# Graph attention layer on eight cores: two hidden-state subtractions moved ahead of the x1 norm in one slot, and a fused scale-and-add in the last group

## Chip, cores and metric

One Trainium2 chip, all 8 of its cores. Each core computes an eighth of the graphs with all of the weights; the cores exchange nothing. The metric is the device time of the slowest core in microseconds, as a median of several executions.

## What is computed

`x` is 128 graphs x 128 nodes x 384, `adj` is an additive attention bias of 128x128 for each graph. Everything is float32.

```python
q, k, v = split_heads(x @ wq + bq), split_heads(x @ wk + bk), split_heads(x @ wv + bv)   # 8 heads of 48
attn = softmax(q @ k.T * 48 ** -0.5 + adj)
x1 = rmsnorm(x + (attn @ v) @ wo + bo, alpha1, gamma1)
x2 = rmsnorm(x1 + silu(x1 @ w1 + b1) @ w2 + b2, alpha2, gamma2)      # hidden width 1536
out = layernorm(x + x2)
# rmsnorm(x, alpha, gamma) = alpha * x / sqrt(mean(x*x) + 1e-6) + gamma
```

## The kernel before, in words

A core has 16 graphs, taken in 8 groups of 2 (the index `b`, 0 or 1, is the graph within a group). Every matmul operand is split into a high part and a low part (`_hi`, `_lo`), and each product is three matmul passes (lo x hi, hi x lo, hi x hi). The high part is written by ScalarE (ACT), the low part, a subtraction, by VectorE (DVE) or GpSimd (POOL).

The program is a hand-written software pipeline. It runs in slots t = 0 to 11; each engine has its own `slot_program(t)`, and engines meet only at semaphores. In slot t four groups are in work: group t is projected to q, k, v; group t-1 (`g_scores`) gets its scores and softmax; group t-2 (`g_attn`) its context, output product and first norm (`x1`); group t-3 (`g_ff`) its feed-forward and second norm; group t-4 (`g_out`) is finished and stored. `groups` is 8 and `last` is 7. So slot 8 is the last with scores (of group 7): it has `g_attn` 6, `g_ff` 5 and `g_out` 4, and no projection. Slot 9 begins with the context of group 7. Slot 10 holds the feed-forward of group 7, the last.

The feed-forward of a group has 6 steps m. `up(g, m)` (L542) is a product into PSUM; ACT makes `h_raw` by Silu and `h_hi` from it (L908, L913); DVE makes `h_lo` in `hidden_lo(g, m)` (L1134); `down(g, m, b)` (L740) multiplies h by w2 and accumulates in `ps_rows`. In slot 8 PE's order is up 0 to 3, up 4, down 0, up 5, down 1, then down 2 and down 3 for both graphs (24 matmuls), the transposes of `x1` of group 6 (L577), and down 4 and 5 (24 matmuls). Then comes slot 9 with `context(7, 0)` and `context(7, 1)` (L595, L599), which multiply v by the transposed probabilities of group 7.

These transposed probabilities are made in two steps: DVE transposes 32x32 blocks (`transpose_blocks`, L1074), and `move_blocks(g)` on the SyncE queue (SP) then stores each graph's blocks to DRAM (L371) and loads them back in another order, four DMAs of 128 KB for each graph (L376). The SP queue is in order, and a DMA whose semaphore isn't there yet keeps all behind it. In slot 8 it holds, in this order: the load of `x_in` for group 7, the load of `x_last` for group 5, `store_y(4)` (L384), which waits for `y_ready` of both graphs of group 4, and `move_blocks(7)`.

In slot 8 DVE does, from `hidden_lo(5, 0)` on: the last normalisation of the probabilities, `norm1(6, 0)` (L1125, L1129), `hidden_lo(5, 1)`, `transpose_blocks(7, 1)`, `norm1(6, 1)`, `layer_norm(4, 1)` (L1162; it sets the `y_ready` that `store_y(4)` waits for), and `hidden_lo(5, 2)` to `(5, 5)`.

POOL waits in each slot for `h_lo[1]` and then adds b2 to `x1` (L517), bo to `x_in` (L480) and gamma2 to `x_last` (L527), each 128x768. It also makes the inverse roots of the norms (L460, L463).

The second norm and the layer norm of a graph: `residual2` (L1143) makes y = ps_rows + x1, ACT sums its squares (L883), POOL makes `inv_rms2`, DVE makes y * inv_rms2 * alpha2 (L1148) and adds `x_last` (L1154), takes the statistics (L1156, L1158), POOL makes `inv_std`, and DVE writes the result (L1162). In slot 10 this is the end of the program, for graph 0 and then for graph 1.

Of the kernel before, what the change touches and what calls it, by code (L numbers as in the profile page):

```python
# [53 lines left out]
def build_layer(nc, x, xT_in, adj, wq, wk, wv, wo, w1, w2, cols, row_values, out):  # L54
# [15 lines left out]
    with ctx:  # L70
# [164 lines left out]
        def live(g):  # L235
            return 0 <= g < groups

        def through(g, each=1):

            return (g + 1) * each  # L240
# [26 lines left out]
        def qk_bank(t, n):  # L267
# [3 lines left out]
            later = ps_work[0], ps_work[1], ps_att[1]  # L271
            return (first_slots[t] if t < len(first_slots) else later)[n][:, 0:2 * toks]

        def down_lag(g):


            return DOWN_LAG if live(g + LAG_FF) else UP_BANKS
# [162 lines left out]
        def _(pool):  # L440
# [60 lines left out]
            def slot_program(t):  # L501
                g_scores, g_attn, g_ff, g_out = t - LAG_SCORES, t - LAG_ATTN, t - LAG_FF, t - LAG_FF - 1
                if live(g_out) and g_out < last:
                    rms2_root(g_out, 1)
                if live(g_attn):
                    for b in range(PAIR):
                        rms1_root(g_attn, b)
                if t == 3:
                    for i in range(1, kd):
                        hidden_weight_lo(i)  # L510
                if live(g_out) and g_out < last:
                    std_root(g_out, 1)
                if live(g_ff):

                    pool.wait_ge(h_lo[1], through(g_ff))
                    pool.wait_ge(x1T_done, through(g_ff))
                    pool.tensor_tensor(x1[:, g_ff % 2], x1[:, g_ff % 2], row(B2),  # L517
                                       ALU.add).then_inc(x1_b2_ready, 1)
                if t >= 2 and live(t + 1):
                    transposed_x_lo(t + 1)  # L520
                if g_scores >= 1 and live(g_scores):
                    bias_residual(g_scores)
                if t == 2:
                    hidden_weight_lo(0)
                if live(g_ff):
                    pool.wait_ge(x_last_loaded, through(g_ff, 16))
                    pool.tensor_tensor(x_last[:], x_last[:], row(GAMMA2),  # L527
                                       ALU.add).then_inc(x_last_biased, 1)
                    for b in range(PAIR) if g_ff == last else range(1):
                        rms2_root(g_ff, b)  # L530
                        std_root(g_ff, b)
# [487 lines left out]
        def _(dve):  # L1019
# [117 lines left out]
            def residual2(g, b):  # L1137
                if b == 0:
                    dve.wait_ge(x1_b2_ready, through(g))
                    if live(g - 1):  # L1140
# [2 lines left out]
                dve.tensor_tensor(y[:, b, :], ps_rows[b][:, 0:d], x1[:, g % 2, b, :],  # L1143
                                  ALU.add).then_inc(res2_ready[b], 1)

            def norm2_and_stats(g, b):
                dve.wait_ge(rms2_ready[b], through(g))
                dve.scalar_tensor_tensor(out=y[:, b, :], in0=y[:, b, :], scalar=inv_rms2[:, b:b + 1],  # L1148
                                         in1=rows[:, ALPHA2, :], op0=ALU.mult,
                                         op1=ALU.mult).then_inc(y_scaled[b], 1)  # L1150
                dve.wait_ge(y_scaled[b], through(g))
                if b == 0:
                    dve.wait_ge(x_last_biased, through(g))
                dve.tensor_tensor(y[:, b, :], y[:, b, :], x_last[:, b, :], ALU.add).then_inc(y_summed[b], 1)  # L1154
                dve.wait_ge(y_summed[b], through(g))
                dve.bn_stats(stats[:, b, :], y[:, b, :]).then_inc(stats_ready[b], 1)  # L1156
                dve.wait_ge(stats_ready[b], through(g))
                dve.bn_aggr(mean_var[:, b, :], stats[:, b, :]).then_inc(var_ready[b], 1)  # L1158
# [25 lines left out]
            def slot_program(t):  # L1184
                g_scores, g_attn, g_ff, g_out = t - LAG_SCORES, t - LAG_ATTN, t - LAG_FF, t - LAG_FF - 1
                whole = slice(None)
                if t == 0:
                    first_x_lo()
                    for c in range(kd):
                        scaled_weight_lo(c)  # L1190
                    for c in range(kd):
                        weight_lo(wk_s, wk_raw, (whole, whole, chunk(c)), wk_hi, c + 1, wk_lo)
                    dve.wait_ge(cols_loaded, 16)
                    dve.tensor_scalar(bq_col, bq_col, scale, None, ALU.mult).then_inc(bq_scaled, 1)
                    for kb in range(kd):
                        weight_lo(wv_s, wv_raw, (whole, kb), wv_hi, kb + 1, wv_lo)
                    dve.wait_ge(bq_scaled, 1)
                    for n in range(3):
                        queries_keys_lo(t, n)
                    for b in range(PAIR):  # L1200
                        values_out(t, b)
                    weight_lo(wo_s, wo_raw, (whole,), wo_hi, 1, wo_lo)
                    weight_lo(w1_s, w1_raw, (whole, 0), w1_hi, 1, w1_lo)
                if t == 1:
                    first_scores()
                if live(g_out) and g_out < last:
                    residual2(g_out, 1)
                if live(g_attn):
                    for b in slot_contexts(g_attn):
                        context_lo(g_attn, b)  # L1210
                if g_attn == 0:
                    dve.wait_ge(rows_loaded, 16 * (len(ROW_NAMES) - 1))
                for b in range(PAIR):
                    if live(g_scores) and t > 1:
                        bias_and_max(g_scores, b)
                    if t == 2:
                        residual1(g_attn, b)
                if live(g_attn) and t > 2:
                    for b in range(PAIR):
                        residual1(g_attn, b)  # L1220
                if live(g_out) and g_out < last:
                    layer_norm(g_out, 0)
                if live(g_scores) and t > 1:
                    for half in range(2):
                        normalise(g_scores, 0, half)
                if live(t) and t > 2:
                    queries_keys_lo(t, 0)
                if live(g_out) and g_out < last:
                    norm2_and_stats(g_out, 1)
                if live(t) and t > 2:  # L1230
                    queries_keys_lo(t, 1)
                if live(g_scores) and not blocks_by_pe(g_scores):
                    transpose_blocks(g_scores, 0)
                if t == 2:
                    for b in range(PAIR):
                        norm1(g_attn, b)
                if live(g_scores) and t > 1:
                    normalise(g_scores, 1, 0)
                if live(t) and t > 2:
                    queries_keys_lo(t, 2)  # L1240
                if t == 2:
                    normalise(g_scores, 1, 1)
                    transposed_x1_lo(g_attn)
                if live(t) and t >= 2:
                    for b in range(PAIR):
                        values_out(t, b)
                if live(g_ff):
                    hidden_lo(g_ff, 0)
                if live(g_scores) and t > 2:
                    normalise(g_scores, 1, 1)  # L1250
                if live(g_attn) and t > 2:
                    norm1(g_attn, 0)
                if live(g_ff):
                    for m in range(1, steps):
                        hidden_lo(g_ff, m)
                        if m == 1:
                            if live(g_scores) and not blocks_by_pe(g_scores):
                                transpose_blocks(g_scores, 1)
                            if live(g_attn):
                                norm1(g_attn, 1)  # L1260
                            if live(g_out) and g_out < last:
                                layer_norm(g_out, 1)
                if live(g_attn) and t > 2:
                    transposed_x1_lo(g_attn)
                if t == 2:
                    for b in range(PAIR):
                        context_lo(g_scores, b)
                if live(g_ff):
                    residual2(g_ff, 0)
                    norm2_and_stats(g_ff, 0)  # L1270
                    if g_ff == last:
                        residual2(g_ff, 1)
                        layer_norm(g_ff, 0)
                        norm2_and_stats(g_ff, 1)
                        layer_norm(g_ff, 1)
# [50 lines left out]
```

## Time and profile before

| | |
|---|---|
| time, median of 3 executions | 384.99 us (384.95 to 386.52) |
| the profiled execution | 383.49 us |
| its spans, cores 0 to 7 | 380.2, 381.6, 381.7, 380.3, 380.3, 379.5, 380.5, 379.6 us |
| granted TensorE clock, cores 0 to 7 | 0.991, 0.988, 0.987, 0.991, 0.996, 0.994, 0.994, 0.991 |
| PE busy on core 2 (the slowest) | 364.1 us, 95% |
| DVE, ACT, POOL busy on core 2 | 250.1, 210.4, 124.9 us |
| chain that ended last | PE 83%, DVE 6%, ACT 4%, DMA 3% |

PE is the engine that the others serve, so the time moves where PE waits, where its clock is down, and at the two ends of the program where it has no work. The chain that ended last is followed back from the last instruction, at each step to what released it. Busy time is no measure for a single edit here.

### The profile page before, as it was taken

Reading aid. Unit: us, or ns where it says so; the run is one execution under the profiler, and the core shown is the slowest. Engines: PE = TensorE matmul, PEld = TensorE weight load, DVE = VectorE, ACT = ScalarE, POOL = GpSimd, SP = SyncE. Lnnn points to the kernel's source line nnn. Section 1 sums busy time; section 2 is a strip of 40 time slices with the busy share of each in tenths; the row PEclk is TensorE's granted clock in tenths of the full one; section 3 lists DMA queues with packets and bytes.
Section 4 is the critical chain, followed back from the end, with each engine's and each line's share of the span. In section 5 each row is a group of like instructions: output and inputs, shape, how many; then the busy total and the mean of one; then the engine's idle time right before and its main releaser. Section 6 shows DMA issues by size and latency. Waiting matters only on the chain.

```text
span 381.7 us, 7903 instructions; the slowest of 8 cores (379.5 to 381.7 us)
## 1 busy us (share of the span) xinstructions
PE 364.1 (95%) x3147; PEld 356.7 (93%) x3147; DVE 250.1 (66%) x435; ACT 210.4 (55%) x576; POOL 124.9 (33%) x140
## 2 busy tenths in 40 slices
PE   6889989999999999999999999999999899999991
PEld 6889988999999999999999999999999899999991
DVE  3467897595389725985379814989269934765725
ACT  4546877983458534764539444674529712733720
POOL 1134054842613143301623124216021802332502
PEclk9989999999999999999999999999999989999998
DMA  6987239338003480154503381130803071110201
GB/s 171 241 248 237 43 77 288 100 55 245 8 15 102 102 223 3 58 125 156 107 2 110 72 237 27 52 82 10 250 11 82 3 238 26 44 41 2 82 2 41
DMA packets 27093, 38.34 MB, mean 100 GB/s; under 512 B 2864, under 2 KB 23472, under 8 KB 27056
## 3 DMA queue, kind: packets, MB, share of 16 engines
q1 hardware_dynamic: 27056, 37.83, 36.1%
q8 instruction: 25, 0.41, 0.5%
q14 instruction: 12, 0.10, 0.1%
HBM read 25.24 MB, written 9.44 MB: 91 GB/s over the span
## 4 chain that ended last, share of the span: by engine, by line
PE 83%; DVE 6%; ACT 4%; DMA 3%; SPq 2%; issue 1%; POOL 1%; POOLq 0%; ACTq 0%; DVEq 0%
PE ps_work L542 27%; PE ps_rows L740 24%; PE ps_rows L542 14%; PE ps_att L542 7%; PE ps_att L627 5%; DMA xT_early<-in_xT 3%; ACT probs L855 2%; PE ps_work L595 2%; PE ps_work L599 1%; PE ps_att L577 1%; SPq L394 1%; PE ps_att L563 1%; DVE x L1129 1%; ACT squares L883 1%; DVE y L1162 1%
## 5 line engine op out<-in xcount | busy, mean ns | idle before, releaser
L1134 DVE TENSOR_TENSOR h_lo<-h_raw,h_hi 128x512 fp32r<-128x512 f32 x48 | 35.5, 750 | 54.0 <-ACT h_hi L913 54.0
L740 PE MATMUL ps_rows<-w_s_hi,h_lo 128*128 128x384 f32 x192 | 65.9, 343 | 1.9 <-DVE h_lo L1134 1.9
L740 PE MATMUL ps_rows<-w_s_hi,h_hi 128*128 128x384 f32 x192 | 65.3, 340 | 0.0
L740 PE MATMUL ps_rows<-w_s_lo,h_hi 128*128 128x384 f32 x192 | 65.2, 340 | 0.0
L542 PE MATMUL ps_work<-x1T_hi,w_s_lo 128*128 128x256 f32 x228 | 64.5, 283 | 0.0
L542 PE MATMUL ps_work<-x1T_lo,w_s_hi 128*128 128x256 f32 x228 | 64.4, 283 | 0.0
L542 PE MATMUL ps_work<-x1T_hi,w_s_hi 128*128 128x256 f32 x228 | 63.9, 280 | 0.0
L908 ACT ACTIVATE h_raw<-ps_work,cols_s 128x256 f32<-128x256 f32 x76 | 31.9, 471 | 54.1 <-PE ps_work L542 51.6
L855 ACT ACTIVATE probs<-probs,neg_max 128x128 f32<-128x128 f32 x128 | 49.6, 391 | 17.9 <-DVE neg_max L1059 17.9
L542 PEld LDWEIGHTS ps_work<-x1T_hi,w_s_hi 128*128 128x128 f32 x228 | 43.3, 190 | 0.0
L460 POOL TENSOR_SCALAR mean_sq<-sum_sq 128x1 f32<-128x1 f32 x32 | 9.4, 295 | 103.1 <-ACT squares L883 54.9
L542 PEld LDWEIGHTS ps_work<-x1T_lo,w_s_hi 128*128 128x128 f32 x228 | 42.8, 188 | 0.0
L542 PEld LDWEIGHTS ps_work<-x1T_hi,w_s_lo 128*128 128x128 f32 x228 | 42.7, 187 | 0.0
L740 PEld LDWEIGHTS ps_rows<-w_s_hi,h_lo 128*128 128x128 f32 x192 | 36.7, 191 | 2.2 <-DVE h_lo L1134 2.2
L740 PEld LDWEIGHTS ps_rows<-w_s_lo,h_hi 128*128 128x128 f32 x192 | 36.7, 191 | 0.0
L740 PEld LDWEIGHTS ps_rows<-w_s_hi,h_hi 128*128 128x128 f32 x192 | 36.6, 191 | 0.0
L913 ACT ACTIVATE h_hi<-h_raw 128x512 fp32r<-128x512 f32 x48 | 30.4, 633 | 1.5
L517 POOL TENSOR_TENSOR x<-x,rows 128x768 f32<-128x768 f32 x8 | 15.3, 1908 | 43.8 <-DVE h_lo L1134 43.8
L883 ACT ACTIVATE squares<-y 128x384 bf16<-128x384 f32 x16 | 8.4, 524 | 38.1 <-DVE y L1143 38.1
L1067 DVE TENSOR_TENSOR probs<-probs,row_inv 128x512 f32<-128x512 f32 x32 | 24.4, 761 | 1.1
L455 POOL TENSOR_TENSOR xT_lo<-xT_raw,xT_hi 128x768 fp32r<-128x768 f32 x6 | 11.0, 1840 | 41.7 <-ACT xT_hi L831 41.7
L855 ACT ACTIVATION_READ_ACCUMULATOR probs<-probs,neg_max 128x1 f32 x128 | 24.3, 190 | 0.0
(176 smaller groups left out, 942.3 us busy)
## 6 DMA issues: line engine op xcount, KB each, us to landing
probs_blocks<-probs SPq DMA_DIRECT2D x12, 512.0 KB, 4.1
probs<-probs_blocks SPq DMA_DIRECT2D x48, 128.0 KB, 3.8
w_s_raw<-in_w SPq DMA_DIRECT2D x6, 768.0 KB, 10.6
x_in<-in_x SPq DMA_DIRECT2D x8, 384.0 KB, 3.3
x_last<-in_x SPq DMA_DIRECT2D x8, 384.0 KB, 3.2
xT_raw<-in_xT SPq DMA_DIRECT2D x7, 384.0 KB, 4.0
qk_last<-qk_flat SPq DMA_DIRECT2D x42, 64.0 KB, 2.4
out<-y SPq DMA_DIRECT2D x7, 384.0 KB, 2.7
```

Of the source, the lines that this page charges most:

```text
L455: pool.tensor_tensor(xT[LO][:], xT_raw[:], xT[HI][:].bitcast(F32), ALU.subtract).then_inc(xT_lo, 1)
L460: pool.tensor_scalar(shifted[:, b:b + 1], source, times, eps, ALU.mult, ALU.add).then_inc(s_shifted[b], 1)
L517: pool.tensor_tensor(x1[:, g_ff % 2], x1[:, g_ff % 2], row(B2), ALU.add).then_inc(x1_b2_ready, 1)
L542: mm = pe.matmul(ps_out, stationary(sta), moving(mov), start=(i == 0), stop=(i == n - 1))
L627: mm = pe.matmul(ps_att[b][:, at:at + P], queries, keys, start=(n == 0), stop=(n == len(PASSES) - 1))
L740: mm = pe.matmul(ps_rows[b][:, 0:d], h[sta][:, m % H_RING, at:at + P], w2_s[mov][:, 2 * m + j], start=(m == 0 and j == 0 and i == 0), stop ...
L855: e = act.activation(by_head(g, b)[:, head], by_head(g, b)[:, head], ACT.Exp, bias=neg_max[:, b, head:head + 1], accum_out=row_sum[:, b, h ...
L883: act.activation(squares[:], y[:, b, :], ACT.Square, accum_out=sum_sq2[:, b:b + 1]).then_inc(sq2_ready[b], 1)
L908: e = act.activation(h_raw[:, m % H_RING, j * toks:(j + 1) * toks], up_bank(g, m)[:, j * toks:(j + 1) * toks], ACT.Silu, bias=b1_col[:, 2 ...
L913: act.activation(h[HI][:, m % H_RING], h_raw[:, m % H_RING], ACT.Copy).then_inc(h_hi[m], 1)
L1067: dve.tensor_tensor(by_head(g, b)[:, heads], by_head(g, b)[:, heads], row_inv[:, b, heads].unsqueeze(2).unsqueeze(3).to_broadcast([P, 4, Q ...
L1134: dve.tensor_tensor(h[LO][:, m % H_RING], h_raw[:, m % H_RING], h[HI][:, m % H_RING].bitcast(F32), ALU.subtract).then_inc(h_lo[m], 1)
```

## The change

In slot 8 alone, `norm1(6, 1)` and `layer_norm(4, 1)` move on DVE from behind `hidden_lo(5, 1)` to behind `hidden_lo(5, 3)`; POOL's add of b2 in this slot waits for `h_lo[3]` in place of `h_lo[1]`. For the last group DVE multiplies y by alpha2 as soon as y is there, into x1's buffer, and later one instruction multiplies this by `inv_rms2` and adds `x_last`.

```diff
+        def lo_first(t):
+
+            return 3 if t == groups else 1
...
-                    pool.wait_ge(h_lo[1], through(g_ff))
+                    pool.wait_ge(h_lo[lo_first(t)], through(g_ff))
                     pool.wait_ge(x1T_done, through(g_ff))
...
+            def last_alpha2(b):
+
+                dve.wait_ge(res2_ready[b], through(last))
+                dve.tensor_tensor(x1[:, last % 2, b, :], y[:, b, :], rows[:, ALPHA2, :],
+                                  ALU.mult).then_inc(y_scaled[b], 1)
...
             def norm2_and_stats(g, b):
                 dve.wait_ge(rms2_ready[b], through(g))
+                if g < last:
...
                 dve.wait_ge(y_scaled[b], through(g))
...
+                if g < last:
+                    dve.tensor_tensor(y[:, b, :], y[:, b, :], x_last[:, b, :], ALU.add).then_inc(y_summed[b], 1)
+                else:
+                    dve.scalar_tensor_tensor(out=y[:, b, :], in0=x1[:, g % 2, b, :], scalar=inv_rms2[:, b:b + 1],
+                                             in1=x_last[:, b, :], op0=ALU.mult,
+                                             op1=ALU.add).then_inc(y_summed[b], 1)
...
                         hidden_lo(g_ff, m)
-                        if m == 1:
-                            if live(g_scores) and not blocks_by_pe(g_scores):
-                                transpose_blocks(g_scores, 1)
+                        if m == 1 and live(g_scores) and not blocks_by_pe(g_scores):
+                            transpose_blocks(g_scores, 1)
+                        if m == lo_first(t):
                             if live(g_attn):
                                 norm1(g_attn, 1)
                             if live(g_out) and g_out < last:
...
                     residual2(g_ff, 0)
+                    if g_ff == last:
+                        last_alpha2(0)
                     norm2_and_stats(g_ff, 0)
                     if g_ff == last:
                         residual2(g_ff, 1)
+                        last_alpha2(1)
                         layer_norm(g_ff, 0)
```

DVE's order in slot 8, from the second `hidden_lo` on. `x_85` is x1; L1074 is the block transpose of group 7, L1125 and L1129 are the first norm of group 6, L1162 the layer norm of group 4. Before:

```order
L1134 TENSOR_TENSOR h_lo<-h_raw,h_hi 128x512
L1074 STREAM_TRANSPOSE probs<-probs 128x1024
L1125 SCALAR_TENSOR_TENSOR x_85<-x_85,inv_rms_102,rows 128x384
L1129 TENSOR_TENSOR x_85<-x_85,rows 128x384
L1162 TENSOR_SCALAR y<-y,mean_var,inv_std 128x384
L1134 TENSOR_TENSOR h_lo<-h_raw,h_hi 128x512 x4
```

The same place in the changed kernel, whose lines are numbered 4 higher here and 16 higher for the layer norm:

```order
L1138 TENSOR_TENSOR h_lo<-h_raw,h_hi 128x512
L1078 STREAM_TRANSPOSE probs<-probs 128x1024
L1138 TENSOR_TENSOR h_lo<-h_raw,h_hi 128x512 x2
L1129 SCALAR_TENSOR_TENSOR x_85<-x_85,inv_rms_102,rows 128x384
L1133 TENSOR_TENSOR x_85<-x_85,rows 128x384
L1178 TENSOR_SCALAR y<-y,mean_var,inv_std 128x384
L1138 TENSOR_TENSOR h_lo<-h_raw,h_hi 128x512 x2
```

Two of the four late subtractions stand ahead of the three instructions of the norms; the block transpose keeps its place.

DVE's last instructions, the second norm of group 7, graph 0 and then graph 1. Before:

```order
L1143 TENSOR_TENSOR y<-ps_rows,x_85 128x384
L1148 SCALAR_TENSOR_TENSOR y<-y,inv_rms_103,rows 128x384
L1154 TENSOR_TENSOR y<-y,x_last 128x384
L1156 BN_STATS stats<-y 128x6
L1158 BN_AGGR mean_var<-stats 128x2
L1143 TENSOR_TENSOR y<-ps_rows,x_85 128x384
L1162 TENSOR_SCALAR y<-y,mean_var,inv_std 128x384
L1148 SCALAR_TENSOR_TENSOR y<-y,inv_rms_103,rows 128x384
L1154 TENSOR_TENSOR y<-y,x_last 128x384
```

The same place in the changed kernel:

```order
L1147 TENSOR_TENSOR y<-ps_rows,x_85 128x384
L1153 TENSOR_TENSOR x_85<-y,rows 128x384
L1168 SCALAR_TENSOR_TENSOR y<-x_85,inv_rms_103,x_last 128x384
L1172 BN_STATS stats<-y 128x6
L1174 BN_AGGR mean_var<-stats 128x2
L1147 TENSOR_TENSOR y<-ps_rows,x_85 128x384
L1153 TENSOR_TENSOR x_85<-y,rows 128x384
L1178 TENSOR_SCALAR y<-y,mean_var,inv_std 128x384
L1168 SCALAR_TENSOR_TENSOR y<-x_85,inv_rms_103,x_last 128x384
```

The number of instructions is the same. One of the two that stood between the inverse root and the statistics now stands right behind the residual; for graph 1 the layer norm of graph 0 comes behind it.

## Rows read from the trace of the kernel before

**Rows 1.** Spans and granted TensorE clock of the cores, the two slowest.

```profile
core 1: 381.6 us, clock 0.988
core 2: 381.7 us, clock 0.987
```

**Rows 2.** Who waited, PE from 250 us on, the same on every core: us, times, longest.

```profile
PE ps_rows L740 <- DVE h_lo L1134: 1.9, 1, 1.9
```

**Rows 3.** The same view on core 4, its other row.

```profile
PE ps_work L595 <- DMA probs<-probs_blocks: 1.9, 2, 1.7
```

**Rows 4.** Chain that ended last, core 4, slots 8 and 9: start us, us, what.

```profile
301.50 1.91 DVE y L1162
...
303.47 0.38 SPq L384
...
303.98 3.64 DMA probs_blocks<-probs
...
311.12 5.09 DMA probs<-probs_blocks
...
316.25 0.65 PE ps_work L595 x16
```

**Rows 5.** The same chain on core 1.

```profile
303.70 1.91 DVE y L1162
...
317.56 0.65 PE ps_work L595 x16
```

**Rows 6.** The same stretch of the chain on core 2.

```profile
303.43 1.89 DVE y L1162
...
305.98 6.02 PE ps_rows L740 x24
...
312.65 4.16 PE ps_rows L740 x24
...
317.83 0.44 PE ps_work L595 x16
```

**Rows 7.** Timeline of ACT on core 2, slot 8, the fourth h_hi: start, us.

```profile
299.76 0.63 ACT L913 ACTIVATE h_hi<-h_raw 128x512 fp32r<-128x512 f32 x1
```

**Rows 8.** Timeline of DVE on core 2, slot 8.

```profile
300.05 1.27 DVE L1125 SCALAR_TENSOR_TENSOR x<-x,inv_rms,rows 128x384 f32<-128x384 f32 x1
...
305.25 2.48 DVE L1134 TENSOR_TENSOR h_lo<-h_raw,h_hi 128x512 fp32r<-128x512 f32 x4
```

**Rows 9.** Timeline of POOL on core 2, slot 8, its third big addition.

```profile
302.97 2.14 POOL L527 TENSOR_TENSOR x_last<-x_last,rows 128x768 f32<-128x768 f32 x1
```

**Rows 10.** Timeline of DVE on core 2, slot 9: the same norms directly behind a subtraction.

```profile
332.82 0.61 DVE L1125 SCALAR_TENSOR_TENSOR x<-x,inv_rms,rows 128x384 f32<-128x384 f32 x1
...
335.48 2.00 DVE L1162 TENSOR_SCALAR y<-y,mean_var,inv_std 128x384 f32<-128x384 f32 x1
```

**Rows 11.** Timeline of DVE on core 2, slot 10: two subtractions beside POOL's additions.

```profile
357.15 4.20 DVE L1134 TENSOR_TENSOR h_lo<-h_raw,h_hi 128x512 fp32r<-128x512 f32 x2 [0.31 <-ACT h_hi L913]
```

**Rows 12.** Core 2: PE by stretch (us, busy, granted clock, DMA), and one early wait.

```profile
308.00:310.00 2.00, 2.00 (x8) 0.50 1.00 395
...
20.00:25.00 5.00, 4.72 (x19) 0.66 0.78 239
...
PE ps_rows L542 <- DVE v_rest L1111: 2.4, 1, 2.4
```

**Rows 13.** Timeline of DVE and PE on core 2 at the end of the program.

```profile
371.78 0.62 DVE L1148 SCALAR_TENSOR_TENSOR y<-y,inv_rms,rows 128x384 f32<-128x384 f32 x1 [1.60 <-POOL inv_rms L463]
...
373.32 0.34 PE L740 MATMUL ps_rows<-w_s_hi,h_hi 128*128 128x384 f32 x1
...
375.95 0.62 DVE L1148 SCALAR_TENSOR_TENSOR y<-y,inv_rms,rows 128x384 f32<-128x384 f32 x1 [0.72 <-POOL inv_rms L463]
376.61 0.56 DVE L1154 TENSOR_TENSOR y<-y,x_last 128x384 f32<-128x384 f32 x1
377.20 0.56 DVE L1156 BATCH_NORM_STATS2 stats<-y 128x6 f32<-128x384 f32 x1
```

More of the change, by code:

```diff
@@ L1144, in residual2 @@
                                   ALU.add).then_inc(res2_ready[b], 1)
+            def last_alpha2(b):
+                dve.wait_ge(res2_ready[b], through(last))
+                dve.tensor_tensor(x1[:, last % 2, b, :], y[:, b, :], rows[:, ALPHA2, :],
+                                  ALU.mult).then_inc(y_scaled[b], 1)
             def norm2_and_stats(g, b):
                 dve.wait_ge(rms2_ready[b], through(g))
-                dve.scalar_tensor_tensor(out=y[:, b, :], in0=y[:, b, :], scalar=inv_rms2[:, b:b + 1],
-                                         in1=rows[:, ALPHA2, :], op0=ALU.mult,
-                                         op1=ALU.mult).then_inc(y_scaled[b], 1)
+                if g < last:
+                    dve.scalar_tensor_tensor(out=y[:, b, :], in0=y[:, b, :], scalar=inv_rms2[:, b:b + 1],
+                                             in1=rows[:, ALPHA2, :], op0=ALU.mult,
+                                             op1=ALU.mult).then_inc(y_scaled[b], 1)
                 dve.wait_ge(y_scaled[b], through(g))
@@ L1153, in norm2_and_stats @@
                     dve.wait_ge(x_last_biased, through(g))
-                dve.tensor_tensor(y[:, b, :], y[:, b, :], x_last[:, b, :], ALU.add).then_inc(y_summed[b], 1)
+                if g < last:
[4 more added lines that the diff above has]
+                                             op1=ALU.add).then_inc(y_summed[b], 1)
                 dve.wait_ge(y_summed[b], through(g))
```

## The prediction, as put on record before the changed kernel was run

> **What bounds the kernel now.** I first read the spans: cores 1 and 2 are the slowest, 0.1 us apart, and both lost some TensorE clock [rows 1]. So an edit counts only as far as it moves these two. Then I asked for PE's waits. From slot 8 on there is one on every core: 1.9 us, for `h_lo` [rows 2]. It is the wait at which the first half of the change aims: `hidden_lo(5, 2)` stands behind three norm instructions on DVE. The reader should then look at the same stretch on another core. Core 4 has behind that wait 1.9 us more, for the probabilities' blocks that come back from DRAM [rows 3]. There the chain that ended last doesn't pass through `h_lo` at all: it goes from the layer norm of group 4 (L1162) to SP's store of y, from there to the store of the blocks, to their loads, and to `context(7, 1)` at 316.25 us [rows 4]. Core 1 shows the same path [rows 5]. Core 2 shows the other: `h_lo` releases PE at 305.98 us, 24 matmuls take 6.02 us where the next 24 take 4.16, and the second context starts at 317.83 [rows 6]. The extra 1.86 us is TensorE's clock, which fell to its lower level (0.50, 1.2 GHz) right behind the wait [rows 12].
>
> So slot 8 has two nearly equal paths to one point, the start of `context(7, 1)`: PE's own work with its wait and slow stretch, and the layer norm with SP's queue behind it. From the end of the layer norm to that start it is 316.25 - 303.41 = 12.8 us on core 4, 317.56 - 305.61 = 12.0 on core 1, both bound by the loads [rows 4, 5]; on core 2 it is 317.83 - 305.32 = 12.5, bound by PE [rows 6]. The change shortens PE's path and lengthens the other.
>
> **The change, part by part.**
>
> *Two subtractions earlier.* `hidden_lo(5, 2)` now starts where the norm did, at 300.05 [rows 8]; the fourth `h_hi` is done at 300.39 [rows 7], before the second of them wants it. Four in a row took 2.48 us, with 0.69 for the last: 0.60 to 0.61 each [rows 8]. So both are done by 301.3, and PE, which came for `h_lo[2]` at 305.98 - 1.9 = 304.1 [rows 2, 6], doesn't wait. It runs its 24 matmuls in 4.2, the six transposes, and 24 matmuls, and comes to `context(7, 0)` at about 304.1 + 4.2 + 0.7 + 4.2 = 313.1 in place of 316.8. The transposes need x1 at 308.3, and `norm1(6, 1)` is through by about 304.
>
> *The two subtractions left behind.* `hidden_lo(5, 4)` now falls under POOL's third addition, which before ended at 305.1 [rows 9] and now moves with POOL's later start to about 307.8. A pair of them beside POOL took 4.20 us [rows 11]; from 305.9 that ends by 310.1 in the worst case, and about 308.8 if only the first is held. PE wants the first at 308.9 and the other 1 us later. I take no wait here; the bound is 0.3 us.
>
> *The layer norm later.* It moves behind two subtractions, +1.21 us. But POOL's big additions now start when the norms do, not 1 us ahead. Slot 9 shows that order: from the start of L1125 to the end of L1162 it is 335.48 + 2.00 - 332.82 = 4.66 us [rows 10], against 305.32 - 300.05 = 5.27 in slot 8 [rows 6, 8]. So the layer norm ends 1.21 - 0.61 = **0.6 us later**, at 305.9. Nothing in SP's queue has changed: `store_y(4)` still stands ahead of `move_blocks(7)` and waits for this layer norm, though the blocks themselves have long been transposed. The loads therefore come 0.6 us later, and `context(7, 1)` starts at 305.9 + 12.0 to 12.8 = 317.9 to 318.7 on core 2 (+0.1 to +0.9), and at +0.6 on core 1. I take +0.6 for the slowest core. Of the 3.7 us that PE gains, none is left: it stands idle from 313.1 until graph 0's blocks are there, some 2 to 3 us, does 1.0 us of work, and waits for graph 1's.
>
> *The clock.* Here the trace has no direct price. PE's wait of 1.9 us in slot 8 was followed by a stretch at the lower level on core 2 [rows 12] but not on core 4, whose mean clock is the highest of all (0.996); the early 2.4 us wait was followed by one too (0.66 over the five microseconds behind it) [rows 12]. The new idle time, in two pieces with light work between them, is longer than either, so I expect a fall. The lower bound is 0, where it comes so early that it passes while PE is waiting; the upper is 1.86, the whole of what core 2 paid. Before, that loss lay beside the loads and cost nearly nothing; now it would come behind them. I take **+1.1**, since the slow stretch should begin between the two waits or just behind the second, and only its second half be paid.
>
> *The last group.* Before, the step from L1154's start to the statistics' start is 377.20 - 376.61 = 0.59 us [rows 13]. The multiplication by alpha2 goes into the time in which DVE waited for the inverse root (1.60 us for graph 0, 0.72 for graph 1 [rows 13]), and the fused instruction takes the slot of the old L1148, 0.62 us. For graph 0 nothing is gained: PE's last matmul ends at 373.66 [rows 13], and graph 1's residual follows it at once before and after. For graph 1 the gain is 0.59 at most. The early multiplication (0.56) pushes the layer norm of graph 0 back by some 0.1, onto POOL's small operations for graph 1's root. I take **-0.5**, with bounds -0.6 and -0.3.
> By the Trainium skill ("VectorE: DVE Perf Modes", Rules for kernel authors) chained operations on this engine aren't worth fusing, and only their number counts. The number here stays two, so by that rule this term is 0 and the sum 0.5 higher; I go by the rows, since what counts is which of the two stands behind the wait.
>
> **Sum.** +0.6 (loads) + 1.1 (clock) - 0.5 (end) = +1.2 us. The profiled execution took 383.49, so 384.7; it was 1.5 below the median of the runs shown, and against that median the change gives 384.99 + 1.2 = **386.2 us**, +0.3%. About 0.5%, 1.9 us, is what a measurement can tell from no change: faster is below 383.1, slower above 386.9.
>
> **Rivals.**
>
> 1. *The same queue, no clock to pay.* The low stretch falls into the waiting, or doesn't come on cores 1 and 2. For it: core 4 waited 1.9 us twice in a short time [rows 2, 3] and its second context ran on at once. Then +0.6 - 0.5: 385.1.
> 2. *The same queue, the clock in full*, on the slowest core or on another that overtakes it: +0.6 + 1.86 - 0.5 = +2.0, up to +2.4 with the loads at 12.8: 387.0 to 387.4. For it: eight cores draw, and the slowest counts.
> 3. *Faster: PE's gain stays.* The blocks of group 7 are there when PE comes, at 313.1 and, for graph 1, 314.1. Then -1.9 (wait), -1.86 (clock) and -0.5 (end) leave 380.7. It needs the loads done within 314.1 - 305.9 = 8.2 us of the layer norm; the rows say 12.0 and 12.8 [rows 4, 5], and in rows 4 the last load is issued only 7.7 us behind it. Each microsecond by which the chain is shorter than 12 gives one back.
> The Trainium skill ("DMA: Bandwidth & Descriptors", Anatomy of one DMA) puts a DMA at about 2.0 us plus its bytes at 436 GB/s; an estimate from this page is 4.4 us for the store of 1 MB, 4.4 for the loads, and with SP's steps some 9.5 us for the chain, which would save about 2.5 us of the start of `context(7, 1)` and give a faster kernel. The measured chain is 2.5 to 3.3 us longer, and the measurement decides.
> 4. *The end gains nothing*, because POOL's root of graph 1 is held up by DVE: 386.7.
>
> **How the numbers follow.** Forecast 0.48, rival 1 0.22, rival 2 0.20, rival 3 0.05, rival 4 0.05. The likeliest case gives 386.2. The range takes the forecast, rivals 1 and 4, and most of rival 2. Low: no clock, loads +0.1, end -0.5, and 0.4 for the scatter of a median: 384.2. High: loads +0.9, end -0.3, clock 1.86, and a little: 387.6. Faster by over 0.5%: rival 3 and a little scatter, 0.07. Slower by over 0.5%: rival 2 and a quarter of the forecast, 0.30. The rest, 0.63, is within 0.5%.
>
> **What would show it.** In the profile after: no wait of PE for `h_lo` on any core; in its place, on all eight, a wait of L595 for the blocks of 3 to 4 us in two parts; the layer norm of slot 8 ending about 5.9 us after the first moved subtraction's start (before, 5.3 after L1125's), and SP's store of y right behind it; the clock down behind 316 us on most cores; at the end L1168 followed by the statistics, 0.6 us less between the last inverse root and the end. I would be wrong if PE found the blocks ready at `context(7, 0)`, if `h_lo[4]` held PE behind the transposes, or if the slowest core came out below 383.

## The result, and the profile after

The changed kernel takes 387.25 us (median of 19 executions), the kernel before 385.13 (19, taken beside it). The ratio is 1.0046, with a 95% interval of 1.0032 to 1.006: **slower by 0.46%**, or 1.8 us. Forecast were 386.2 us against 384.99, +0.3%, in a range of 384.2 to 387.6. One of the 19 executions, of 425 us with one die at a lower clock, is left out of the ratio, here as below. The profiled execution took 387.49 us, with a span of 385.7 on its slowest core, 5.

The spans and clocks of the changed kernel, core by core:

```profile
core 0: 382.9 us, clock 0.987
core 1: 383.1 us, clock 0.985
core 2: 382.8 us, clock 0.987
core 3: 382.6 us, clock 0.991
core 4: 384.7 us, clock 0.987
core 5: 385.7 us, clock 0.988
core 6: 382.5 us, clock 0.987
core 7: 382.6 us, clock 0.985
```

Before, six of the eight cores stood at 380.5 or less; now none is below 382.5. First look at who waits. PE's waits from 250 us on, core 5, against [rows 2, 3]:

```profile
PE ps_work L599 <- DMA probs<-probs_blocks: 5.1, 2, 3.9
```

The wait for `h_lo` is gone on all eight cores, and each waits for the blocks instead: 3.4, 4.3, 3.8, 4.4, 5.0, 5.1, 3.7 and 4.5 us on cores 0 to 7. What sets the end of that wait is in the chain that ended last (start us, us, what), core 5, as in [rows 4, 5]:

```profile
304.37 1.93 DVE y L1178
...
306.36 0.38 SPq L388
...
306.87 3.72 DMA probs_blocks<-probs
...
313.99 5.71 DMA probs<-probs_blocks
...
319.74 1.08 PE ps_work L599 x16
320.82 0.85 PE ps_work L603 x16
321.68 3.50 PE ps_att L546 x15
```

The reader should see two things: the layer norm of group 4 (L1178) releases SP, and SP's store of y stands ahead of the blocks; and each half of the second context takes longer (1.08 and 0.85 us, where core 1 before took 0.65 and 0.44). PE by stretch says why (us, busy, granted clock, DMA share, GB/s), core 5, beside [rows 12]:

```profile
314.00:316.00 2.00, 0.00 (x0) 1.00 1.01 250
316.00:318.00 2.00, 0.58 (x22) 1.00 1.05 200
318.00:320.00 2.00, 0.78 (x28) 0.59 0.18 35
320.00:322.00 2.00, 2.00 (x34) 0.50 0.04 8
322.00:324.00 2.00, 2.00 (x11) 0.50 0.00 0
324.00:330.00 6.00, 6.00 (x41) 0.90 0.00 0
```

The clock goes to its lower level (0.50, 1.2 GHz) in the second wait and stays there through more than 5 us of the work behind it. On cores 0, 2, 4 and 6 the low stretch was as long as here. On cores 1, 3 and 7 it was half as long, as on core 1:

```profile
316.00:318.00 2.00, 1.47 (x32) 0.75 0.51 123
318.00:320.00 2.00, 1.30 (x28) 0.50 0.00 0
320.00:322.00 2.00, 2.00 (x28) 0.90 0.03 8
```

DVE's timeline of slot 8 on core 5, beside [rows 8, 10]:

```profile
300.48 1.25 DVE L1138 TENSOR_TENSOR h_lo<-h_raw,h_hi 128x512 fp32r<-128x512 f32 x2
301.65 0.61 DVE L1129 SCALAR_TENSOR_TENSOR x<-x,inv_rms,rows 128x384 f32<-128x384 f32 x1
302.29 2.08 DVE L1133 TENSOR_TENSOR x<-x,rows 128x384 f32<-128x384 f32 x1
304.29 2.00 DVE L1178 TENSOR_SCALAR y<-y,mean_var,inv_std 128x384 f32<-128x384 f32 x1
306.21 2.92 DVE L1138 TENSOR_TENSOR h_lo<-h_raw,h_hi 128x512 fp32r<-128x512 f32 x2
```

And DVE at the end of the program, for graph 1, beside [rows 13]:

```profile
378.24 0.56 DVE L1147 TENSOR_TENSOR y<-ps_rows,x 128x384 f32<-128x384 f32 x1 [0.48 <-PE ps_rows L744]
378.84 0.56 DVE L1153 TENSOR_TENSOR x<-y,rows 128x384 f32<-128x384 f32 x1
379.31 0.47 DVE L1178 TENSOR_SCALAR y<-y,mean_var,inv_std 128x384 f32<-128x384 f32 x1
380.50 0.62 DVE L1168 SCALAR_TENSOR_TENSOR y<-x,inv_rms,x_last 128x384 f32<-128x384 f32 x1 [0.71 <-POOL inv_rms L467]
381.15 0.56 DVE L1172 BATCH_NORM_STATS2 stats<-y 128x6 f32<-128x384 f32 x1
```

**Three lengths carry the case**, and every experiment is read by them. They are read on each of the eight cores from the timelines of DVE and PE: A, from the end of the block transpose of graph 1 to the end of slot 8's layer norm; B, from there to the start of `context(7, 1)`; C, from there to the end of the span.

| kernel | A, us | B, us | C, us (mean) |
|---|---|---|---|
| before | 5.20 | 12.0 to 12.85 on the five cores that wait for the blocks, 12.3 on the others | 64.01 to 64.07 (64.05) |
| changed | 5.74 | 12.3 to 13.7 | 64.24 to 65.96 (65.16) |
| e1, end only | 5.20 | 12.05 to 13.9 | 63.43 to 63.50 (63.47) |
| e2, slot 8 only | 5.74 | 11.9 to 13.9 | 64.43 to 66.75 (65.40) |
| e3, layer norm ahead | 0.36 | PE doesn't wait | 63.41 to 63.56 (63.47) |
| e4, blocks ahead on SP | 5.74 | PE doesn't wait | 63.43 to 63.52 (63.46) |
| e5, before, blocks ahead | 5.20 | no wait for blocks | 64.03 to 64.11 (64.07) |
| e7, POOL early | 6.67 | 12.3 to 13.85 | 64.05 to 65.90 (65.30) |
| e8, PE kept busy | 5.74 | 12.2 to 13.2 | 63.40 to 63.62 (63.48) |

The three leave out when the block transpose ends. The change doesn't reach so far forward, and still this time scatters with the early waits of each core: 298.0 to 300.4 us over the eight cores before, 298.7 to 300.6 in the changed kernel. The slowest cores, 1 and 2 before and 5 now, are ones where it ended late.

### The profile page after: what moved, and what is told of

It is laid out like the page before. It is cut to its first block, busy times and chain, and to the rows that moved or that the text cites. A ratio compares the mean times of both kernels' runs of the same rounds, so it can differ in the third digit from the quotient of the medians.

```text
span 385.7 us, 7904 instructions; the slowest of 8 cores (382.5 to 385.7 us)
## 1 busy us (share of the span) xinstructions
PE 364.9 (95%) x3147; PEld 356.2 (92%) x3147; DVE 252.0 (65%) x435; ACT 210.6 (55%) x576; POOL 124.8 (32%) x140
## 4 chain that ended last, share of the span: by engine, by line
PE 80%; DVE 5%; DMA 5%; ACT 4%; SPq 2%; issue 1%; POOL 0%; POOLq 0%; ACTq 0%; DVEq 0%
PE ps_work L546 26%; PE ps_rows L744 22%; PE ps_rows L546 14%; PE ps_att L546 8%; PE ps_att L631 5%; DMA xT_early<-in_xT 3%; ACT probs L859 2%; PE ps_work L599 2%; DMA probs<-probs_blocks 1%; PE ps_work L603 1%; PE ps_att L581 1%; DMA probs_blocks<-probs 1%; SPq L398 1%; PE ps_att L567 1%; SPq L380 1%
## 5 line engine op out<-in xcount | busy, mean ns | idle before, releaser
L1138 DVE TENSOR_TENSOR h_lo<-h_raw,h_hi 128x512 fp32r<-128x512 f32 x48 | 37.1, 783 | 53.6 <-ACT h_hi L917 53.5
L1071 DVE TENSOR_TENSOR probs<-probs,row_inv 128x512 f32<-128x512 f32 x32 | 25.3, 789 | 1.1
L467 POOL TENSOR_TENSOR inv_rms<-mean_sq,neg_half 128x1 f32<-128x1 f32 x32 | 23.2, 725 | 2.7
```

The costliest lines, as they stand in the source:

```text
L467: pool.tensor_tensor(result[:, b:b + 1], shifted[:, b:b + 1], neg_half[:], ALU.pow).then_inc(s_result[b], 1)
L1071: dve.tensor_tensor(by_head(g, b)[:, heads], by_head(g, b)[:, heads], row_inv[:, b, heads].unsqueeze(2).unsqueeze(3).to_broadcast([P, 4, Q ...
L1138: dve.tensor_tensor(h[LO][:, m % H_RING], h_raw[:, m % H_RING], h[HI][:, m % H_RING].bitcast(F32), ALU.subtract).then_inc(h_lo[m], 1)
```

## Experiments

The theory: the moved layer norm holds SP's queue, the blocks come later than PE, and TensorE's clock falls in the waiting; the end gains for itself. All ratios are to the kernel before.

### e1 and e2: each half alone

e1 keeps the changed end and takes slot 8 back:

```diff
-            return 3 if t == groups else 1
+            return 1
```

> Only the fused end; slot 8 as before. My theory: the end's term is its own, -0.55 us (in the changed kernel the stretch from graph 1's last residual to the last layer norm is 5.12 us against 5.67), nothing in slot 8 moves: ratio to the kernel before 0.9986 (0.998 to 0.9995). Rival (fusing gives nothing): ratio 1.000, and the stretch from the last residual to the end of L1178 stays 5.7 us.

Measured: 383.54 us, ratio 0.9977 (0.9959 to 0.9995). C is 63.47 on all cores where it was 64.05: -0.58. The end of the program alone is a gain. The ratio lies just below the range that was expected (0.998 to 0.9995); 0.58 us would be 0.9985, which is inside its interval.

e2 keeps slot 8's part of the change and takes back `last_alpha2` and the fused instruction:

```diff
                     residual2(g_ff, 0)
-                    if g_ff == last:
-                        last_alpha2(0)
...
                         residual2(g_ff, 1)
-                        last_alpha2(1)
...
```

> Only the reordering of slot 8; the end as before. Theory (SP's queue behind the later layer norm, and the clock behind the loads): +2.3 us, the whole loss of the changed kernel and the 0.55 that the end gave back: ratio 1.006 (1.004 to 1.008), PE waits 3.4 to 5.1 us for the blocks on every core. Rival (the loss comes from the end, such as DVE against POOL there): ratio 1.000 to 0.995.

Measured: 386.62 us, ratio 1.0057 (1.0039 to 1.0075), with waits for the blocks of 2.8 to 4.7 us. The loss lies in slot 8 alone. The wait of one core fell short of the expected 3.4.

### e3 and e4: take the layer norm out of the way of the blocks, in two places

e3 is the changed kernel with the layer norm of slot 8 left ahead of the two moved subtractions:

```diff
+                        if t == groups and m == 1:
+                            layer_norm(g_out, 1)
                         if m == lo_first(t):
                             if live(g_attn):
                                 norm1(g_attn, 1)
-                            if live(g_out) and g_out < last:
+                            if t != groups and live(g_out) and g_out < last:
                                 layer_norm(g_out, 1)
```

> The changed kernel, but in slot 8 the layer norm of group 4 stays behind the first two subtractions, ahead of the two moved ones; only the x1 norm moves. Theory: SP's store of y and with it the store of the blocks start at about 300.6 instead of 305.9 (one layer norm, 0.4 us, behind the block transpose), the blocks are back near 313, PE waits for nothing of 0.5 us or more in slots 8 and 9 and its clock stays up: about 380.9 us, ratio 0.989 (0.987 to 0.992). Rival A (the loads are slow for themselves, whenever they start): PE still waits 3 us or more, ratio 1.002 or more. Rival B (the clock alone makes the loss): PE waits 2 us or more but no stretch is slow: ratio 0.999.

Measured: 379.36 us, ratio 0.9867 (0.9841 to 0.9893), just below the expected 0.987 to 0.992. On no core does PE wait between 250 us and the end. On core 1, the slowest, DVE shows the layer norm at 0.44 us where it took 2.00 beside POOL:

```profile
300.39 0.44 DVE L1178 TENSOR_SCALAR y<-y,mean_var,inv_std 128x384 f32<-128x384 f32 x1
300.75 1.28 DVE L1138 TENSOR_TENSOR h_lo<-h_raw,h_hi 128x512 fp32r<-128x512 f32 x2
```

and the chain that ended last holds only PE here:

```profile
309.23 4.16 PE ps_rows L744 x24
313.39 0.57 PE ps_work L599 x16
313.96 0.44 PE ps_work L603 x16
314.40 0.44 PE ps_work L599 x16
```

On every core the first context starts 12.9 us behind the end of the block transpose. The prediction has 13.0 for a PE that waits for nothing (313.1, where core 2's transpose ended at 300.1).

e4 leaves DVE as changed and turns round two entries of SP's queue:

```diff
+                if t == groups:
+                    move_blocks(g_scores)
+                    store_y(g_out)
-                if live(g_out):
+                elif live(g_out):
                     store_y(g_out)
-                if live(g_scores) and not blocks_by_pe(g_scores):
+                if t != groups and live(g_scores) and not blocks_by_pe(g_scores):
                     move_blocks(g_scores)
```

> The changed kernel, but in slot 8 SP moves the blocks before it stores y of group 4; DVE's order is the changed one. Theory: the layer norm is late (5.9 us after the moved subtractions begin) and costs nothing, since nothing is queued behind it that PE needs: as e3_norm_early, ratio 0.989 (0.987 to 0.993), perhaps 0.3 us worse, as the store of y now lands just when the next residual wants the buffer. Rival (what costs is the lateness of the layer norm for another reader, not SP's queue): ratio 1.003 or more, as the changed kernel.

Measured: 379.38 us, ratio 0.9865 (0.9838 to 0.9892), again just below what was expected, and the 0.3 us that was feared for the store of y isn't there. The layer norm is as late as in the changed kernel (A is 5.74), and it costs nothing. This separates the two: not the lateness of the layer norm, but what SP holds behind it. SP's queue on core 2:

```profile
294.64 6.01 SPq L375 DMA_DIRECT2D probs_blocks<-probs  x2
300.69 4.52 SPq L380 DMA_DIRECT2D probs<-probs_blocks  x8
306.09 0.40 SPq L388 DMA_DIRECT2D out<-y  x1
```

Graph 0's blocks now leave at 294.6, as soon as they are there. The store of y behind them delays nobody. Either version beats both kernels by over 1%.

### e5: the same turn of the queue, in the kernel before

The edit is e4's, on the kernel before.

> The kernel before (subtractions late, old end), with SP moving the blocks of group 7 before it stores y of group 4. Theory: the kernel before was held by two equal paths, so taking one away alone gives little: PE still waits 1.9 us for h_lo and loses clock behind it on about half of the cores; the waits for the blocks are gone on all. Ratio 0.998 (0.996 to 1.000), against 0.9865 when both are gone and the end is fused. Rival (SP's queue was the whole bound of the kernel before): ratio 0.990 or less.

Measured: 383.45 us, ratio 0.9974 (0.9954 to 0.9993). No core waits for the blocks; all eight still wait 1.9 us for `h_lo`, and on six of them the 24 matmuls behind it are slow. The chain on core 1:

```profile
304.09 0.61 DVE h_lo L1137
304.70 0.04 issue
304.74 6.00 PE ps_rows L743 x24
```

and on core 4, where the clock stayed at 1.00 from 300 to 325 us:

```profile
303.79 4.43 PE ps_rows L743 x24
```

So the kernel before had two paths of nearly one length. Each edit alone gives 0.3% or a loss; both together, with the end's gain, give 1.35%. The two moved subtractions are worth (1 - 0.9865) - (1 - 0.9974) - (1 - 0.9977) = 0.9% once the queue is out of the way, give or take 0.4 by the three intervals.

### e7: a larger dose of the same delay

```diff
-                    pool.wait_ge(h_lo[lo_first(t)], through(g_ff))
+                    pool.wait_ge(h_lo[1], through(g_ff))
```

> The changed kernel, but POOL's big additions in slot 8 start behind h_lo[1] as before, so they lie beside the two moved subtractions. Theory: DVE and POOL take turns, the layer norm ends some 0.8 us later than in the changed kernel, and the start of the second context and the end of the program move by the same 0.8 us: ratio to the kernel before 1.007 to 1.008 (changed kernel in the comparison with rounds: 1.0046). Rival (DVE's order of the norms isn't what sets the loads): as the changed kernel, 1.0046 or less.

Measured: 387.31 us, ratio 1.0085 (1.005 to 1.0121). A grows from 5.74 to 6.67 us on every core, +0.93. DVE on core 1 shows where: the two moved subtractions now stand beside POOL's additions.

```profile
299.15 3.65 DVE L1138 TENSOR_TENSOR h_lo<-h_raw,h_hi 128x512 fp32r<-128x512 f32 x2
302.73 2.19 DVE L1129 SCALAR_TENSOR_TENSOR x<-x,inv_rms,rows 128x384 f32<-128x384 f32 x1
304.95 0.56 DVE L1133 TENSOR_TENSOR x<-x,rows 128x384 f32<-128x384 f32 x1
305.43 0.47 DVE L1178 TENSOR_SCALAR y<-y,mean_var,inv_std 128x384 f32<-128x384 f32 x1
```

The profile shows the larger dose: `context(7, 1)` starts 19.50 us behind the end of the block transpose (A + B, mean of the cores), against 18.75 in the changed kernel and 18.46 in e2. The times don't settle it, as this interval overlaps that of the changed kernel (1.0032 to 1.006). Of the nine executions behind the ratio, six took 385.6 to 387.6 us, and three took 390.3 to 390.9, with two cores at a clock of 0.96 where the others have 0.98 to 0.99; without these three the ratio would be 1.0065. What POOL's later start is worth is thus shown as 0.93 us of the layer norm, and not as time.

### e8: the clock by itself

```diff
+            def keep_busy(n):
+                pe.wait_ge(silu_ready[2], through(last - 2))
+                for _ in range(n):
+                    pe.matmul(ps_att[1][:, 0:2 * P], w1_s[HI][:, 0, 0:P], w1_s[HI][:, 0, 0:2 * P], start=True, stop=True)
...
                     for b in slot_contexts(g_attn):
+                        if t == groups + 1:
+                            keep_busy(20 if b == 0 else 8)
                         context(g_attn, b)
```

> The changed kernel with added work that nobody reads: 20 matmuls of 256 columns on PE ahead of the first context of group 7 and 8 ahead of the second, into a bank that is free there, about 2.4 and 1.0 us, so inside PE's waits for the blocks. It separates the clock from the queue. Theory: the waits keep their ends (the second context starts where it did, 12 to 13.4 us behind the layer norm), the clock doesn't fall behind them, and the two contexts and the 36 matmuls behind run at full speed: 1.0 to 2.0 us better than the changed kernel, ratio to the kernel before 1.000 (0.998 to 1.002). Rival (no clock loss, only later loads): ratio 1.0046 or more, as the added work can only delay.

Measured: 383.93 us, ratio 0.9994 (0.9977 to 1.001). The kernel does more work than the changed one and is faster. B stays (12.2 to 13.2 us: the blocks are as late as ever), and C is 63.48 in place of 65.16. The clock on core 0 in the stretch where the changed kernel's was down:

```profile
314.00:316.00 2.00, 1.88 (x16) 1.00 1.08 214
316.00:318.00 2.00, 1.68 (x37) 1.00 0.57 110
318.00:320.00 2.00, 2.00 (x41) 1.00 0.00 0
```

So of the changed kernel's time 65.16 - 63.48 = 1.7 us is the clock (0.8 to 2.5, by core), and it can be had back while the blocks come as late as ever.

## Why the prediction held, and where it was off

*PE's wait for `h_lo` goes.* Right, on all eight cores. It was worth nothing in the changed kernel, since the other path was as long or longer; e5 and e4 together show that it is worth 0.9% without that path.

*The layer norm ends later and holds SP's queue.* Right in mechanism, shown by e3 and e4, which undo it in two different places with one result. Forecast +0.6 us; A grew by 0.54. The waits for the blocks came to 3.4 to 5.1 us, where 3 to 4 was named, and on core 7 in one piece.

*DVE and POOL.* That the norms go as in slot 9 was right: L1129 took 0.61 and L1178 2.00 us, and from the start of the one to the end of the other it was 4.64 us against the 4.66 of slot 9. The first of the subtractions left behind was held by POOL's last addition (2.92 us for the two), and PE didn't wait for it.

*The loads.* This term was sized too small: forecast +0.6, and A + B grew by 1.2 us in the mean of the cores (17.57 to 18.75). The bound was too tight. B was taken as 12.0 to 12.8 us from two cores of one execution; it reached 13.7 in the changed kernel and 13.9 in e1 and e2. On the slowest core it was 13.45, which alone makes 1.5 us against core 1 before. Of eight cores the slowest counts, so the upper end of the scatter belonged in the sum. The prediction's estimate from the Trainium skill ("DMA: Bandwidth & Descriptors", Anatomy of one DMA), 9.5 us for this chain, would have given a faster kernel (rival 3). That section's fit is for DMAs issued by GpSimd, and these are issued by SP; where PE waited for the blocks, B was never under 11.9 us. One reading was off as well: core 2's second context began at 317.64 us by the timeline, not 317.83, so its B was 12.3 and not 12.5. Core 2's +0.1 to +0.9 would have been +0.3 to +1.1, and the +0.6 stays.

*The clock.* This is the other mis-sized term: forecast +1.1 with an upper bound of 1.86, measured 1.7 in the mean and up to 2.5 (e8 against the changed kernel; 2.7 in e2 against before). The bound came from the one slow stretch of core 2 before. What failed is the assumption that there is only one such stretch: on core 5 the clock was down from the second wait until past 324 us, twice the length of core 2's before, and so it was on cores 0, 2, 4 and 6 (C of 65.14 to 65.96). The other three had a single stretch, in part beside the wait: core 3 paid 1.4 us (C of 64.87), cores 1 and 7 0.8 (64.31 and 64.24), near the forecast's own case. So rival 2, the clock in full, is the case that came about on the slowest cores, and its 387.0 is nearer to the measured 387.25 than the forecast's 386.2. The range held because it took in most of that rival, not because the terms were right.

*The end.* Forecast -0.5, measured -0.58 alone (e1) and, in the changed kernel, 5.12 us against 5.67 from the last residual to the last layer norm. By the Trainium skill ("VectorE: DVE Perf Modes", Rules for kernel authors), fusing chained operations for speed isn't worth it and their number is what to keep low. The number is the same here, so by that rule this term would be 0. The trace doesn't agree in this place: one of the two instructions left the path.

*The profile against the medians.* The slowest core of the profiled execution is 4.0 us longer than before, the medians 1.8 to 2.1. Of the 4.0, 0.4 lies ahead of the end of the block transpose, where nothing was changed, 1.7 in A + B and 1.9 in C. A profile is one execution, and B and the clock scatter; the medians measure the change.

What stays open: whether B is longer by the change at all. Its median is 12.97 us in the changed kernel against 12.26 on the five waiting cores before. But e1, whose slot 8 is that of the kernel before, has 12.73 on its five waiting cores, e2, whose slot 8 is the changed one, has 12.72, and e8 12.48. So most of the 0.7 us is scatter between executions, as far as these runs can tell. On core 7 a part of it is the clock, since this core went from a slow first context to the next without a wait.

## What to carry to other kernels

Before a step is moved behind another, follow what its semaphore releases, queue by queue: here a store that nobody was in a hurry for stood ahead of DMAs that PE needed, and 0.54 us on DVE delayed the whole kernel. Where two paths of one length meet, an edit of one shows nothing or a loss, and the pair of edits is what has to be tried (e5 and e2 alone 0.9974 and 1.0057; together, with the end's gain, 0.9865). A wait of PE can cost, beyond its own length, a slow stretch behind it, so a wait that moves to a new place has to be priced with both.

## What the runs showed of the hardware that was not expected

Light work between two waits didn't keep TensorE's clock up in the changed kernel. On core 5, PE was busy 0.58 of 2 us and 0.78 of 2 us between waits, and the clock fell to 0.50 for over 6 us. It fell on all eight cores, while 28 matmuls of 256 columns in the same gaps (e8) kept it at 1.00 on all eight from 300 to 325 us. In the kernel before, a wait of 1.9 us was followed by a fall on cores 0, 2, 3 and 7 and by none on 1, 4, 5 and 6, with the same program; core 4 then waited another 1.9 us for the blocks, and its clock stayed at 1.00 all the same.
